# An expert layer's second product computed with its weight held in the array and transposed back, and the last token chunk finished in two halves

**Profiler page.** The page is one execution under the profiler, slowest core; times in us unless marked ns, Lnnn a source line. Parts: engine busy times, 40 slices in busy tenths (PEclk is TensorE's granted clock), DMA queues, the critical chain, the costliest instruction groups (busy, mean ns, idle before and its releaser), DMA issues.

```text
span 108.6 us, 3205 instructions
## 1 busy us (share of the span) xinstructions
PE 89.2 (82%) x1030; PEld 63.9 (59%) x1030; DVE 77.6 (71%) x277; ACT 69.8 (64%) x197; POOL 61.4 (57%) x116
## 2 busy tenths in 40 slices
PE   2964356588988999999999999998899899999400
PEld 2631043456665777777777776776587674789300
DVE  0088849999898798888888889885347543277972
ACT  5025616094889988898888989856641576448330
POOL 6063793914143654745568736653357663998980
PEclk9999555555799999999999999999997559999955
DMA  2892000000000000000000000000000000000112
GB/s 57 219 391 110 0 0 0 3 0 6 0 0 3 6 0 0 9 0 6 0 0 9 3 0 6 0 0 6 0 0 6 0 0 0 0 3 0 48 51 94
DMA packets 1886, 2.81 MB, mean 26 GB/s; under 512 B 336, under 2 KB 1232, under 8 KB 1872
## 3 DMA queue, kind: packets, MB, share of 16 engines
q1 hardware_dynamic: 1584, 2.27, 5.9%
q10 hardware_dynamic: 288, 0.36, 1.3%
HBM read 2.11 MB, written 0.52 MB: 24 GB/s over the span
## 4 chain that ended last, share of the span: by engine, by line
PE 60%; DVE 13%; POOL 8%; issue 6%; ACT 5%; DMA 4%; POOLq 1%; DVEq 0%; ACTq 0%
PE bank L946 9%; PE bank L904 8%; PE bank L894 6%; PE bank L1003 6%; PE bank L956 4%; DMA x_all<-in_x 4%; PE bank L918 4%; POOL rstd L700 4%; PE bank L1087 3%; PE bank L928 3%; PE bank L965 3%; DVE stack L493 3%; PE bank L1075 3%; PE bank L983 2%; PE bank L974 2%
## 5 line engine op out<-in xcount | busy, mean ns | idle before, releaser
L493 DVE TENSOR_REDUCE stack<-bank 128x4 f16<-128x512 f32 x32 | 20.8, 690 | 2.0 <-PE bank L904 1.9
L324 ACT ACTIVATE prob<-bank 128x512 f32<-128x512 f32 x32 | 18.9, 594 | 5.2 <-PE bank L928 3.8
L772 POOL TENSOR_TENSOR og<-og,rden 128x128 f32<-128x128 f32 x16 | 6.4, 403 | 21.0 <-DVE og L512 21.0
L485 DVE COPY qk_t<-bank 128x1024 f16<-128x1024 f16 x16 | 11.0, 688 | 6.1 <-PE bank L894 6.1
L762 POOL TENSOR_TENSOR stack<-qkg,stack 128x256 f16<-128x256 f32 x16 | 11.0, 689 | 6.5 <-ACT qkg L302 6.4
L1003 PE MATMUL bank<-ones,ident 128*128 128x256 f16 x64 | 12.6, 373 | 1.9 <-POOL ident L781 1.9
L700 POOL TENSOR_TENSOR rstd<-rstd,neg_half 128x4 f32<-128x4 f32 (+1 forms) x13 | 13.2, 1015 | 1.1
L894 PEld LDWEIGHTS bank<-ident,stack 128*128 128x128 f16 x128 | 9.6, 108 | 6.2 <-POOL stack L762 2.6
L904 PE MATMUL bank<-qk_t 48*128 48x128 f16 x128 | 12.2, 234 | 0.8 <-DVE qk_t L485 0.8
L894 PE MATMUL bank<-ident,stack 128*128 128x128 f16 x128 | 11.1, 237 | 1.4 <-POOL stack L762 1.4
L946 PE MATMUL bank<-prob,v_aug 128*32 128x128 f32 x256 | 10.7, 287 | 0.7 <-ACT x_t L290 0.4
(11 more groups left out here) (113 smaller groups left out, 203.8 us busy)
## 6 DMA issues: line engine op xcount, KB each, us to landing
w_in<-in_w SPq DMA_DIRECT2D x2, 256.0 KB, 5.6
w_in<-in_w SPq DMA_DIRECT2D x1, 512.0 KB, 5.8
out<-res SPq DMA_DIRECT2D x3, 128.0 KB, 1.7
x_all<-in_x SPq DMA_DIRECT2D x2, 128.0 KB, 4.8
x_all<-in_x SPq DMA_DIRECT2D x1, 256.0 KB, 5.4
b_b<-in_b SPq DMA_DIRECT2D x1, 256.0 KB, 5.8
vectors_b<-in_vectors ACTq DMA_DIRECT2D x1, 224.0 KB, 5.0
out<-res ACTq DMA_DIRECT2D x1, 128.0 KB, 1.7
```

The source lines that it names most:

```text
L324: nc.scalar.activation(prob[:, s % 2, a], s2_p[a], ACT.Exp, scale=HD ** -0.5).then_inc(exp_done[a], 1)
L485: nc.vector.tensor_copy(qk_t[:, b], tqk_p).then_inc(tqk_copied, 1)
L493: nc.vector.tensor_reduce(q[:, :, a, SHIFT], s1_p[a], AX, ALU.max, negate=True).then_inc(max_done[a], 1)
```

**Starting point.**

| | before |
|---|---|
| median of 3 runs | 110.52 us (110.5 to 110.55) |
| the profiled execution's own time | 110.59 us |
| its span in the profile | 108.6 us |
| PE busy | 89.2 us (82%) |
| DVE busy | 77.6 us (71%) |
| ACT busy | 69.8 us (64%) |
| POOL busy | 61.4 us (57%) |

**Computes.**

```python
x = x + conv(ln_c(x))                       # attention along each of the 16 rows, gated
t = to_tokens(x)                            # 2048 tokens x 64
u = ln_t(t)
w_top, i_top = top2(softmax(capped(softmax(mean(u) @ Wr + br))))   # then softmax over the two
h = gelu(einsum('nd,edf->enf', u, W1) + b1)      # first product, 64 -> 128
y = einsum('enf,efd->end', h, W2) + b2           # second product, 128 -> 64
z = sum_of_two_experts(w_top * y) + u
out = t + layer_norm(z) * gamma + beta
```

**Change tried.**

`fc2` now holds `w2_sel` in the array and streams the hidden values past it, 256 tokens at a time; the two halves of a chunk go to partitions 0 to 63 and 64 to 127 of one bank. The result lies with the features on the partitions, so ScalarE copies it to `z_t`, and TensorE turns it back with two transposes of 128 by 128 for each chunk. The order on TensorE and ScalarE is rewritten around this. In the layer norm, chunks 2 and 3 take a fused center-and-weight on VectorE; the last chunk is added, measured, raised to its power and finished in two halves of two rows. GpSimd adds the final residual for chunks 0, 1 and 2, all after its last `power`; before, it added chunks 0 and 1 between the powers and VectorE added chunk 2. A fifth store is added: rows 12 and 13 go out on SyncE's queue behind the first three chunks, rows 14 and 15 on ScalarE's.

```diff
-        z_p = [bank[c][:, 0:CHUNK * DIM].rearrange("t (s d) -> t s d", s=CHUNK) for c in range(CHUNKS)]
+        z_tp = [bank[b][:, 0:2 * TOK].rearrange("d (i t) -> d i t", i=2) for b in (0, 2, 0, 2)]
+
+        z_p = [[bank[b][:, 0:CHUNK * DIM].rearrange("t (s d) -> t s d", s=CHUNK) for b in pair]
+               for pair in ((1, 1), (3, 3), (1, 1), (4, 5))]
 
...
                 r = slice(c * CHUNK, (c + 1) * CHUNK)
                 sp.wait_ge(res_ok[c], 1)
                 sp.dma_start(out_d[:, r, :], res[:, r, :]).then_inc(stored, 16)
-            sp.wait_ge(stored, 16 * CHUNKS)
+            r = slice(ROWS - 4, ROWS - 2)
+            sp.wait_ge(res_ok[CHUNKS - 1], 1)
+            sp.dma_start(out_d[:, r, :], res[:, r, :]).then_inc(stored, 16)
+            sp.wait_ge(stored, 16 * (CHUNKS + 1))
...
             nc.scalar.activation(table_warm[:, :], neg_half[:, 0:1], ACT.Gelu)
 
-            act.wait_ge(b1_sel_ok, 2)
-            for c in range(CHUNKS):
+            def gelus(c):
+
                 for j in range(2):
                     n = 2 * c + j
                     act.wait_ge(fc1_done, n + 1)
                     nc.scalar.activation(hid[:, j, c * 512:(c + 1) * 512], bank[n][:, :], ACT.Gelu,
                                          bias=b1_sel[:, j:j + 1], scale=1 / WSCALE).then_inc(gelu_done, 1)
 
-            for c in range(CHUNKS - 1):
+            def copy_z_t(c):
+
+                act.wait_ge(fc2_done, c + 1)
+                if c >= 2:
+                    act.wait_ge(z_back, 2 * (c - 1))
+                if c < CHUNKS - 1:
+                    nc.scalar.activation(z_t[:, c % 2], z_tp[c], ACT.Copy).then_inc(z_t_ok, 1)
+                else:
+                    nc.scalar.activation(z_t[:, c % 2, 0], z_tp[c][:, 0, :], ACT.Copy).then_inc(z_t_ok, 1)
+                    nc.scalar.activation(z_t[:, c % 2, 1], z_tp[c][:, 1, :], ACT.Copy).then_inc(z_t_ok, 1)
+
+            def scale_z(c):
+
                 if c < 2:
                     act.wait_ge(zg_pool_ok, c + 1)
                 else:
...
+            act.wait_ge(b1_sel_ok, 2)
+            gelus(0)
+            gelus(1)
+            copy_z_t(0)
+            gelus(2)
+            copy_z_t(1)
+            gelus(3)
+            copy_z_t(2)
+            copy_z_t(3)
+            scale_z(0)
+            scale_z(1)
+            scale_z(2)
+            r = slice(ROWS - 2, ROWS)
+            act.wait_ge(res_ok[CHUNKS], 1)
             act.dma_start(out_d[:, r, :], res[:, r, :]).then_inc(stored, 16)
...
 
 
-            def add_z(c):
-
-                r = slice(c * CHUNK, (c + 1) * CHUNK)
-                dve.wait_ge(fc2_done, c + 1)
+            def add_z(first, end, back, added):
+
+                r = slice(first, end)
+                c = first // CHUNK
+                dve.wait_ge(z_back, back)
                 dve.wait_ge(tn_b2_ok, c + 1)
-                nc.vector.tensor_tensor(z[:, r, :], z_p[c], tn_b2[:, r, :], ALU.add).then_inc(z_ok, 1)
-
-            def stats_z(c):
-                dve.wait_ge(z_ok, c + 1)
-                for s in range(c * CHUNK, (c + 1) * CHUNK):
+                nc.vector.tensor_tensor(z[:, r, :], z_p[c][first % CHUNK // 2][:, first % CHUNK:first % CHUNK + end - first, :],
+                                        tn_b2[:, r, :], ALU.add).then_inc(z_ok, 1)
+                dve.wait_ge(z_ok, added)
+                for s in range(first, end):
                     last = nc.vector.bn_stats(stats3[:, s, :], z[:, s, :])
                 last.then_inc(stats3_ok, 1)
 
-            def moments_z(c):
-                dve.wait_ge(stats3_ok, c + 1)
-                for s in range(c * CHUNK, (c + 1) * CHUNK):
+            def moments_z(first, end, added):
+                dve.wait_ge(stats3_ok, added)
+                for s in range(first, end):
                     last = nc.vector.bn_aggr(mv3[:, s, :], stats3[:, s, :])
                 last.then_inc(mv3_ok, 1)
 
@@ -653,34 +686,41 @@
                 dve.wait_ge(mv3_ok, c + 1)
                 nc.vector.tensor_tensor(zc[:, r, :], z[:, r, :], mv3[:, r, 0:1].broadcast_to(WIDE), ALU.subtract).then_inc(zc_ok, 1)
 
-            def weight_z(c):
-                r = slice(c * CHUNK, (c + 1) * CHUNK)
-                dve.wait_ge(zc_ok, c + 1)
+            def weight_z(first, end, added):
+
+                dve.wait_ge(mv3_ok, added)
                 dve.wait_ge(ld["vectors"], 16)
-                nc.vector.tensor_tensor(zg[:, r, :], zc[:, r, :], gamma_b.unsqueeze(1).broadcast_to(WIDE),
-                                        ALU.mult).then_inc(zg_ok, 1)
-
-
-            for c in range(CHUNKS):
-                add_z(c)
-                stats_z(c)
-                if c == 3:
-                    weight_z(2)
-                moments_z(c)
+                for s in range(first, end):
+                    last = nc.vector.scalar_tensor_tensor(out=zg[:, s, :], in0=z[:, s, :], scalar=mv3[:, s, 0:1], in1=gamma_b,
+                                                          op0=ALU.subtract, op1=ALU.mult)
+                last.then_inc(zg_ok, 1)
+
+            def finish_z(first, end, powers, weighted, done):
+
+                dve.wait_ge(zg_ok, weighted)
+                dve.wait_ge(rstd3_ok, powers)
+                dve.wait_ge(t_beta_ok, CHUNKS)
+                for s in range(first, end):
+                    last = nc.vector.scalar_tensor_tensor(out=res[:, s, :], in0=zg[:, s, :], scalar=rstd3[:, s:s + 1],
+                                                          in1=t_beta[:, s, :], op0=ALU.mult, op1=ALU.add)
+                last.then_inc(done, 1)
+
+
+            for c in range(2):
+                add_z(c * CHUNK, (c + 1) * CHUNK, 2 * c + 2, c + 1)
+                moments_z(c * CHUNK, (c + 1) * CHUNK, c + 1)
                 center_z(c)
-            weight_z(CHUNKS - 1)
-            c = CHUNKS - 2
-            r = slice(c * CHUNK, (c + 1) * CHUNK)
-            dve.wait_ge(t_beta_ok, CHUNKS)
-            dve.wait_ge(zn_ok, CHUNKS - 1)
-            nc.vector.tensor_tensor(res[:, r, :], zn[:, r, :], t_beta[:, r, :], ALU.add).then_inc(res_ok[c], 1)
-            c = CHUNKS - 1
-            dve.wait_ge(rstd3_ok, c + 1)
-            dve.wait_ge(zg_ok, 2)
-            for s in range(c * CHUNK, ROWS):
-                last = nc.vector.scalar_tensor_tensor(out=res[:, s, :], in0=zg[:, s, :], scalar=rstd3[:, s:s + 1],
-                                                      in1=t_beta[:, s, :], op0=ALU.mult, op1=ALU.add)
-            last.then_inc(res_ok[c], 1)
+            add_z(8, 12, 6, 3)
+            moments_z(8, 12, 3)
+            weight_z(8, 12, 3)
+            add_z(12, 14, 7, 4)
+            moments_z(12, 14, 4)
+            add_z(14, 16, 8, 5)
+            moments_z(14, 16, 5)
+            weight_z(12, 14, 4)
+            weight_z(14, 16, 5)
+            finish_z(12, 14, 4, 2, res_ok[CHUNKS - 1])
+            finish_z(14, 16, 5, 3, res_ok[CHUNKS])
...
-            for c in range(CHUNKS):
+            def finish_res(c):
+
+                r = slice(c * CHUNK, (c + 1) * CHUNK)
+                pool.wait_ge(zn_ok, c + 1)
+                nc.gpsimd.tensor_tensor(res[:, r, :], zn[:, r, :], t_beta[:, r, :], ALU.add).then_inc(res_ok[c], 1)
+
+            for c in range(2):
+                r = slice(c * CHUNK, (c + 1) * CHUNK)
                 pool.wait_ge(mv3_ok, c + 1)
                 power((c * CHUNK, (c + 1) * CHUNK), mv3, rstd3, 1.0, EPS_LN, rstd3_ok)
-                if c < 2:
-                    r = slice(c * CHUNK, (c + 1) * CHUNK)
-                    pool.wait_ge(zc_ok, c + 1)
-                    pool.wait_ge(ld["vectors"], 16)
-                    nc.gpsimd.tensor_tensor(zg[:, r, :], zc[:, r, :], gamma_b.unsqueeze(1).broadcast_to(WIDE),
-                                            ALU.mult).then_inc(zg_pool_ok, 1)
-                if 0 < c < CHUNKS - 1:
-                    r = slice((c - 1) * CHUNK, c * CHUNK)
-                    pool.wait_ge(zn_ok, c)
-                    nc.gpsimd.tensor_tensor(res[:, r, :], zn[:, r, :], t_beta[:, r, :], ALU.add).then_inc(res_ok[c - 1], 1)
+                pool.wait_ge(zc_ok, c + 1)
+                pool.wait_ge(ld["vectors"], 16)
+                nc.gpsimd.tensor_tensor(zg[:, r, :], zc[:, r, :], gamma_b.unsqueeze(1).broadcast_to(WIDE),
+                                        ALU.mult).then_inc(zg_pool_ok, 1)
+            pool.wait_ge(mv3_ok, 3)
+            power((8, 12), mv3, rstd3, 1.0, EPS_LN, rstd3_ok)
+            pool.wait_ge(mv3_ok, 4)
+            power((12, 14), mv3, rstd3, 1.0, EPS_LN, rstd3_ok)
+            pool.wait_ge(mv3_ok, 5)
+            power((14, 16), mv3, rstd3, 1.0, EPS_LN, rstd3_ok)
+            finish_res(0)
+            finish_res(1)
+            finish_res(2)
...
             def fc2(c):
 
-                pe.wait_ge(gelu_done, 2 * c + 2)
                 pe.wait_ge(w2_sel_ok, 2)
-                for i in range(CHUNK):
-                    s = c * CHUNK + i
-                    for j in range(2):
```

(39 more changed lines are left out.)

**Forecast.** The end was bound by GpSimd's order: last moments near 104.3 us, last power ending at 105.3 us, three additions at 107.55 us, last store at about 107.9 us, 1.45 us later than before, giving 112.0 us, range 111.0 to 113.6.

**Effect.** New time over old: 1.0098, so slower.

| | before | after |
|---|---|---|
| median | 110.47 us (108.78 to 111.92, 42 runs) | 111.28 us (109.76 to 111.98, 42 runs) |
| ratio | | 1.0098, 95% interval 1.0063 to 1.0132 |
| the profiled execution's own time | 110.59 us | 109.89 us |
| its span | 108.6 us | 108.2 us |

The kernel became slower by 1.0%: the ratio is taken over the faster executions of each kernel, those within 1.5% of its fastest, while the medians are over all 42 and differ by 0.81 us. Executions of either kernel scatter by 2 to 3%. The two profiled ones differ in how long TensorE was granted half its clock ahead of the expert part, and the one profiled after the change happened to have the better start.

The account below looks back on a forecast made before the run.

Parts of the forecast that it names:

- The new product: TensorE's second product: eight passes of 256 columns into two partition groups take 0.9 to 1.3 us a chunk, against 1.97 us.
- the rival that the two partition groups save nothing: TensorE's second product: groups don't overlap, it takes as long as before plus the hop, time nears 114 us; no separate chance.
- The hop through ScalarE and the transposes: Added per chunk after the second product: ScalarE copy, two transposes, semaphores; eats most of the 0.7 to 1 us removed.
- The last moments: VectorE's moments for the last rows reach GpSimd near 104.3 us, against 104.00 us before.
- The last power: GpSimd's power over two columns takes about 1.0 us with its first step and ends at 105.3 us.
- the three additions: GpSimd adds three chunks after its last power, 0.75 us each, ending at 107.55 us.
- SyncE was to issue chunk 2's store: End of SyncE's queue: chunk 2's store takes 0.35 us, then rows 12 and 13 go at about 107.9 us.
- The strongest way to no loss: At the end, the new product runs so far ahead that GpSimd never waits, giving 110.4 us; same time had chance 0.05.
- the last issue: Store of rows 12 and 13 on SyncE, issued at about 107.9 us, 1.45 us later than the last store before.
- The prediction's sum for the same work: GpSimd without waits from `tn_b2`'s end at 96.34 us: powers, weightings and additions reach 106.0 us, last store near 106.4 us.

**Why the prediction was right.**

The prediction was 112.0 us, 1.5 us slower than before, in a range of 111.0 to 113.6 us; measured were 111.28 us, a ratio of 1.0098 (1.0063 to 1.0132). **The main cause is GpSimd's work at the end: its three final additions (2.08 us together) stand behind its last power, and the last stores behind them, where two of the additions used to lie between the powers and the third was VectorE's.** With these late additions alone put into the kernel before, without the new product, the time was 1.0113 times that of before (1.0023 to 1.0203), and the stretch from the first matmul of the first expert product to the end grew from 18.13 to 19.31 us; the whole change makes it 19.19 us. With the whole change and the additions put back (two between GpSimd's powers, the third on VectorE) it was 18.45 us.

- The new product was to take 0.9 to 1.3 us a chunk instead of 1.97 us. Right: 1.08 us, so the rival that the two partition groups save nothing is out. The Trainium skill, "TensorEngine Tiling (Array Packing)", section "Performance Considerations", advises this swap of stationary and moving operand with column tiling where the moving side has at most 64 columns; this trace agrees, 1.97 to 1.08 us.
- The hop through ScalarE and the transposes was to eat most of it. Right as far as it goes: of some 0.9 us for each of three chunks, 0.44 us in all was left when VectorE began chunk 2's sums. Where the rest went was told only in part. In the kernel with the new product alone those sums also began 0.44 us earlier, and the stretch to the end was 18.05 us, 0.08 us less than before (ratio 0.9987, 0.9926 to 1.0048). From its second power on GpSimd went there from one piece of work to the next without waiting, so earlier sums waited for it. What the product gained lay off the path that sets the end.
- The last moments were to reach GpSimd 0.3 us later than before, and its last power to begin with them. This is the term that was mis-sized, and in neither kernel did the last power wait for the last moments. They were ready 13.16 us into the stretch before and 13.10 us after, but GpSimd was still at its own earlier work and began the last power at 13.54 and 13.39 us: 0.15 us earlier after the change. That is 0.45 us of the error. The last power then took 1.18 us with its first step (1.0 us expected), and the three additions 2.08 us (2.25 us expected); that these two nearly cancel is luck.
- SyncE was to issue chunk 2's store and, behind it, that of rows 12 and 13. Right. Rows 12 and 13 were finished 2.8 us before their store was issued. With that store put first in SyncE's order and nothing else altered, the stretch to the end fell from 19.19 to 18.82 us, and the ratio to before was 1.006 (1.0003 to 1.0117).
- The strongest way to no loss was to be that GpSimd never waits. That was nearly so, and the loss came all the same: from the end of `tn_b2` to the end of the additions GpSimd took 10.76 us, of which it waited 0.52 us. Without these waits the last issue would still come about 0.5 us later than before, an estimate from these rows. The prediction's sum for the same work, 9.65 us, was 0.6 us short.
- In sum, the last issue was expected 1.45 us later than before and came 1.05 us later (17.06 against 16.01 us into the stretch).

The row of the last moments before the change (first matmul at 90.46 us); after it they were ready at 102.06 us (first matmul at 88.96 us):

```profile
103.25 0.37 DVE L648 BATCH_NORM_AGGREGATE mv<-stats 128x2 f32<-128x6 f32 x4
```

What was not foreseen is that late additions also slow VectorE. With the additions late in the kernel before, its four finishing instructions took 2.23 us instead of 0.87 us beside them, and their store, not the one behind the additions, became the last. In the changed kernel the same effect stretched the finish of the last two rows to 1.36 us, while the first two, ahead of the additions, took 0.47 us; there it was covered by the longer wait on SyncE's queue.

What stays open is how the loss divides. No run parted the order of the additions from the move of the third one to GpSimd. By the traces, GpSimd's work from its first power to its last instruction grew from 9.10 to 10.53 us with the whole change; three additions in place of two are 0.6 us of that, and two short powers in place of one are 0.7 us (2.23 against 1.53 us). So much of the loss is work added to an engine that hardly waits, and not order alone.

With the additions put back, 0.32 us stay (18.45 against 18.13 us). In that kernel GpSimd began the last chunk's powers at the same point as before, 13.54 us into the stretch. From there the two half powers took 2.31 us where one power took 1.53 us, and the finish behind them, of two rows instead of four, 0.48 instead of 0.87 us; that leaves the last issue 0.44 us later, and its store, half as large, landed 0.1 us sooner. This puts the residue down to the halves in that trace, but no run took the halves away by themselves. Untested is also the fused weighting of chunk 2 on VectorE (0.87 us), which stands ahead of the sums of rows 12 and 13: with the whole change GpSimd waited 0.29 us for the moments of these rows.

**What to carry to other kernels.**

Before speeding up a stage, look whether the engine behind it ever idles: in the kernel before GpSimd waited for another engine only once, 0.34 us, in the 9.1 us from the start of the first power to the end of the last, so 0.9 us a chunk saved on TensorE was worth 0.08 us at the end.

```profile
98.87 0.42 POOL L699 TENSOR_SCALAR rstd<-mv 128x4 f32<-128x4 f32 x1 [0.34 <-DVE mv L648]
```

Such an engine should be given no more work, as here a third addition and a second short power. Work that is ready early should fill its waits ahead of the last step, and not stand behind that step: with the additions moved behind in the kernel before, GpSimd waited 1.25 us for VectorE's moments instead of 0.34 us. And a queue that issues in order should be given its stores in the order in which they become ready. Splitting the last piece to shorten the tail pays only if the split step's cost falls with its size: this power cost 0.7 to 0.8 us for two columns and 1.0 to 1.2 us for four.

**What the runs showed of the hardware.**

VectorE's `scalar_tensor_tensor` of 128 x 64, both tensors in SBUF, took 276 ns each while GpSimd was idle, and 275 ns each beside GpSimd's last power (0.81 us) in the changed kernel. Beside GpSimd's additions of 717 ns each, four of them took 273 to 758 ns, with a median of 714 ns, here in the kernel before with late additions (duration min/median/max):

```profile
L677 DVE SCALAR_TENSOR_TENSOR res<-zg,rstd,t_beta x4: 273/714/758, 104.5 to 106.4; 128x64 f32<-128x64 f32 x4
```

Three of the four were slowed. Each of these lasted about as long as one addition, while the additions themselves were not slowed (717 ns, and 720 to 750 ns before). That looks like waiting for a whole instruction of the other engine rather than like shared bandwidth. The Trainium skill, "SBUF — State Buffer", section "Who interferes with whom", states that an instruction of VectorE with two inputs in SBUF contends with one of GpSimd that reads SBUF, and calls their shared pair of ports an exclusive lock. The trace agrees as to the additions. Beside the power, which reads SBUF too, it shows no slowing, and no final addition here took more than 0.75 us, so none waited long for VectorE.
